# Second layers of the flow network with the data moving through TensorE's column groups

### What does this kernel compute?

```python
def reference(x, ...):                       # x: (4, 64, 256, 256) f32
    xg = x.mean(axis=1, keepdims=True)
    gx, gy = conv(xg, sobel_x, pad=1), conv(xg, sobel_y, pad=1)
    slope = sqrt(gx * gx + gy * gy + 1e-6)
    terrain = tile(concat([xg, slope, gx / (slope + 1e-6), gy / (slope + 1e-6)]), (1, 64, 1, 1))
    h = lrelu(bn_eval(conv(terrain, tfp_w1, tfp_b1), bn1_g, bn1_b))      # 64 channels
    flow_pref_logits = conv(h, tfp_w2, tfp_b2)                           # 1x1, 64 -> 8
    cur = flow_pref_logits
    for _ in range(3):
        w = softmax(cur, axis=1)
        u = concat([w, flow_pref_logits], axis=1)
        d = lrelu(bn_eval(conv(u, fuc_w1, fuc_b1, pad=1), bn2_g, bn2_b)) # 3x3, 16 -> 32
        cur = cur + conv(d, fuc_w2, fuc_b2)                              # 1x1, 32 -> 8
    final_fw = softmax(cur, axis=1)
    convergence = sigmoid(calculate_inflow(final_fw))    # sum of 8 shifted channels
    entropy = -sum(final_fw * log(final_fw + 1e-8), axis=1) / log(8)
    gully, ridge = split(conv(x, carver_w, carver_b, pad=1), 2, axis=1)  # 3x3, 64 -> 128
    return x + conv(concat([x, convergence * gully, entropy * ridge]), fusion_w, fusion_b)
```

### What does the change do?

The operands of the second layers are exchanged. The weights (W2P padded to 32 columns, K2) are stationary, and the activations move, 512 columns at a time. Each such matmul writes 32 partitions of the bank HP, tile j at partitions 32j to 32j+31. Three groups are made per block, each at the end of a slot after the main tile: the four logits tiles, four tiles of rounds 1 and 2, and two tiles of round 0. In the next slot ScalarE copies the bank to KT and adds the bias, and TensorE transposes KT back into OP with four transposes. DVE reads OP as before. The bias additions of GpSimd (`base`) and the semaphores for them are gone. V is gone: DVE writes D and ScalarE's Prelu works in place, and D and HD have four buffers where V, D and HD had two each. CUR has four where it had five, T and ACC one where they had two, and XS has 16 rows where it had 18. The last softmax and everything behind it is four slots later (MAPS_AT, TURN_MAPS_AT, MAIN_AT).

```diff
-SOFT_AT = (9, 22, 35, 48)
+SOFT_AT = (9, 22, 35, 52)
+UPDATE_AT = {1: 22, 2: 35, 3: 51}
 TERRAIN_AT = -3
 FEATURES_AT = 0
 HIDDEN_AT = (1, 3, 5, 7)
 LOGITS_AT = 8
-MAPS_AT = 59
-TURN_MAPS_AT = 62
-MAIN_AT = 65
+MAPS_AT = 63
+TURN_MAPS_AT = 66
+MAIN_AT = 69
+
+
+GROUP_AT = {7: "logits", 2: (1, 2), 5: (0,)}
...
+    def make_group(self, s):
+
+        kind = GROUP_AT.get(s % 8)
+        if kind is None:
+            return None
+        if kind == "logits":
+            b = s // 8
+            return ("logits", b) if 0 <= b < self.NB else None
+        tiles = {}
+        for n, r in enumerate(kind):
+            for g in range(2):
+                p = CONV_AT[r, g]
+                e = p + (s - p) % 8
+                b = (s - e) // 8
+                if 0 <= b < self.NB:
+                    tiles[2 * n + g] = (r, b, g)
+        return ("tiles", tiles) if tiles else None
...
-        V = sb("V", [P, 2, BANK])
-        D = sb("D", [P, 2, BANK])
+        D = sb("D", [P, 4, BANK])
...
-                    n = what[1] * 4 + what[2]
-                    if n >= 2:
-                        act.wait_ge(lg_made, n - 1)
-                    if n == 0:
+                    b, q = what[1:]
+                    if b > 0:
+                        act.wait_ge(hp_made, S.hp_no["group", 8 * b - 1])
+                    elif q == 0:
                         act.wait_ge(t_weights, 1)
-                    nc.scalar.activation(HD[:, n % 2], HP[:], ACT.Prelu, bias=GB[:, 1:2], scale=GB[:, 0:1],
+                    nc.scalar.activation(HD[:, q], HP[:], ACT.Prelu, bias=GB[:, 1:2], scale=GB[:, 0:1],
                                          alpha=0.2).then_inc(hp_read, 1)
...
+            def read_group(s):
+
+                kind, what = S.group[s]
+                lanes, bias = slice(0, P), VEC[:, 9:10]
+                if kind == "tiles":
+                    lanes, bias = slice(min(what) * 4 * FL, (max(what) + 1) * 4 * FL), VEC[:, 8:9]
+                act.wait_ge(hp_made, S.hp_no["group", s])
+                if S.group_no[s] > 1:
+                    act.wait_ge(op_made, S.group_no[s] - 1)
+                nc.scalar.activation(KT[lanes], HP[lanes, :], ACT.Identity, bias=bias[lanes]).then_inc(hp_read, 1)
...
+                if s - 1 in S.group:
+                    read_group(s - 1)
...
-                        if rn > 2:
-                            act.wait_ge(op_made, rn - 2)
-                        nc.scalar.activation(D[:, rn % 2], V[:, rn % 2], ACT.Prelu, alpha=0.2).then_inc(d_made, 1)
+                        nc.scalar.activation(D[:, rn % 4], D[:, rn % 4], ACT.Prelu, alpha=0.2).then_inc(d_made, 1)
...
+                    if rn > 4:
+                        dve.wait_ge(hp_made, taken_by[rn - 4])
+                    nc.vector.scalar_tensor_tensor(D[:, rn % 4], CP[:], GB[:, 2:3], LC[:, (2 * b + g) % 8], ALU.mult,
                                                    ALU.add).then_inc(cp_read, 1)
...
-                    src = OP[:, OWN:2 * OWN].rearrange("p (h c k) -> p c h k", c=2, k=FL)
-                    bias = spread(B1F, [[0, 2], [0, CR], [1, FL]])
-                    nc.vector.tensor_tensor(by_pixel(LE[:]), src, bias, ALU.add).then_inc(lw_made, 1)
+                        dve.wait_ge(exp_in, S.soft_no[0, b - 1])
+                    src = OP[:].rearrange("p (h r) -> p h r", r=4 * FL)[:, :, 0:2 * FL]
+                    src = src.rearrange("p h (c k) -> p c h k", c=2)
+                    nc.vector.tensor_copy(by_pixel(LE[:]), src).then_inc(lw_made, 1)
...
-                        dve.wait_ge(base_made, base_no[r - 1, b])
-                        src = OP[:, 0:OWN].rearrange("p (h c k) -> p c h k", c=2, k=FL)
-                        nc.vector.tensor_tensor(by_pixel(cur(b)), src, by_pixel(cur(b)), ALU.add).then_inc(updated, 1)
+                        first = [j for j, tile in S.group[s - 1][1].items() if tile == (r - 1, b, 0)][0]
+                        src = OP[:, first * P:first * P + OWN].rearrange("p (h c k) -> p c h k", c=2, k=FL)
+                        if r == 1:
+                            was = own("lw", b)
+                            if b >= 4:
+                                dve.wait_ge(exp_in, S.soft_no[3, b - 4])
+                            dve.wait_ge(rows_done["lw"], b + 1)
+                        else:
+                            was = by_pixel(cur(b))
+                            dve.wait_ge(exp_in, S.soft_no[r - 1, b])
+                        nc.vector.tensor_tensor(by_pixel(cur(b)), src, was, ALU.add).then_inc(updated, 1)
...
-            def logits(s):
-
-                before = S.hp.get(s - 1)
-                if before is None or before[0] != "hidden":
-                    return
-                b, q = before[1:]
-                n = 4 * b + q
-                op_free(s)
-                pe.wait_ge(hp_read, S.hp_no[before])
-                for w in range(4):
-                    col = OWN + (w * QPX + 2 * q) * FL
-                    made = nc.tensor.matmul(OP[:, col:col + 2 * FL], HD[:, n % 2, w * P:w * P + P], W2P[:], start=True,
-                                            stop=True)
-                made.then_inc(lg_made, 1)
...
-            def update(s):
-
-                tile = S.conv.get(s - 1)
-                if tile is None or tile[0] == "lc":
-                    return
-                r, b, g = tile
-                rn = S.round_no[tile]
-                op_free(s)
-                pe.wait_ge(d_made, rn)
+            def second_layers(s):
+
+                kind, what = S.group[s]
+                n = S.hp_no["group", s]
+                pe.wait_ge(hp_read, n - 1)
+                if kind == "logits":
+                    for q in range(4):
+                        made = nc.tensor.matmul(HP[32 * q:32 * q + 32, :], W2P[:], HD[:, q], start=True, stop=True)
+                else:
+                    pe.wait_ge(d_made, max(S.round_no[tile] for tile in what.values()))
+                    for j, tile in what.items():
+                        made = nc.tensor.matmul(HP[32 * j:32 * j + 32, :], K2[:], D[:, S.round_no[tile] % 4], start=True,
+                                                stop=True)
+                made.then_inc(hp_made, 1)
+
+            def turn_back(s):
+
+                kind, what = S.group[s]
+                pe.wait_ge(hp_read, S.hp_no["group", s])
+                op_free(s + 1)
+                lo, hi = (0, 4) if kind == "logits" else (min(what), max(what) + 1)
+                lanes = slice(32 * lo, 32 * hi)
                 for w in range(4):
-                    col = g * P + w * 4 * FL
-                    made = nc.tensor.matmul(OP[:, col:col + 4 * FL], D[:, rn % 2, w * P:w * P + P], K2[:], start=True,
-                                            stop=True)
+                    if kind == "logits":
+                        dst = OP[:, w * P:w * P + P]
+                    else:
+                        dst = OP[:].rearrange("p (j n) -> p j n", n=P)[:, lo:hi, w * 32:w * 32 + 32]
+                    made = nc.tensor.transpose(dst, KT[lanes, w * P:w * P + P], ID[lanes, lanes])
                 made.then_inc(op_made, 1)
...
                 turn(s + 1)
-                logits(s)
-                update(s)
+                if s - 1 in S.group:
+                    turn_back(s - 1)
                 if s in S.hp:
                     hp(S.hp[s])
                 m = S.tile_at(s)
                 if m is not None:
                     main(m)
+                if s in S.group:
+                    second_layers(s)
```

More of the change, by code:

```diff
@@ L95, in __init__ @@
         self.hp, self.hp_no = {}, {}
+        self.group, self.group_no = {}, {}
         self.chunk = {}
@@ L98, in __init__ @@
         for k in range(1, self.bands):
-            at = 64 * k - 96
+            at = 64 * k - 92
             for c in range(2 * CCHUNKS):
@@ L126, in __init__ @@
                 hp = ("maps", mb)
-            k = (s + 30) // 64
-            if (s + 30) % 64 == 0 and 0 < k < self.bands:
+            k = (s + 28) // 64
+            if (s + 28) % 64 == 0 and 0 < k < self.bands:
                 hp = ("mean", k)
@@ L132, in __init__ @@
                 self.hp_no[hp] = len(self.hp_no) + 1
+            group = self.make_group(s)
+            if group is not None:
+                self.group[s] = group
+                self.group_no[s] = len(self.group_no) + 1
+                self.hp_no["group", s] = len(self.hp_no) + 1
+    def make_group(self, s):
[14 more added lines that the diff above has]
+        return ("tiles", tiles) if tiles else None
     def block_at(self, s, at):
@@ L138, in band_at @@
     def band_at(self, s, at):
-        k, rest = divmod(s - at + 30, 64)
+        k, rest = divmod(s - at + 28, 64)
         return k if rest == 0 and 0 < k < self.bands else None
@@ L155, in slots, with program @@
         return range(self.first, self.last + 1)
-def program(nc, B, x, vec, tfp1, w2p, mask, fuc1, fuc2, b1f, b2f, carver, wfgr, wfx, ident, ce, out):
```

(75 more changed lines are left out.)

5 lines of the change are left out of this document (removed).

### Where does the old version spend its time?

How to read it: one execution, slowest core, us unless ns; L and a number is a source line. 1 busy time by engine, 2 the same in 40 slices (tenths; PEclk the granted TensorE clock), 3 DMA queues, 4 the chain that set the end, 5 groups by cost and what they waited for, 6 DMA issues and landing times.

```text
span 3391.1 us, 53347 instructions
## 1 busy us (share of the span) xinstructions
PE 3213.7 (95%) x16568; PEld 2536.8 (75%) x16568; DVE 2645.4 (78%) x4573; ACT 2429.2 (72%) x3879; POOL 1899.2 (56%) x2816
## 2 busy tenths in 40 slices
PE   0788999999999999999999999999999999999988
PEld 0556777777777777777777777777777787777766
DVE  5146888888888888888888888888888877888887
ACT  1346777777777777777777777787777777777665
POOL 3555566556656556565665566566554444454443
PEclk9978999999999999999999999999999999999999
DMA  5323555555554655555555555556544444545554
GB/s 143 104 58 89 124 121 124 123 126 118 132 119 113 142 123 122 118 130 124 118 128 122 123 122 132 118 114 141 123 101 98 106 105 98 109 104 115 108 120 102
DMA packets 282758, 394.78 MB, mean 116 GB/s; under 512 B 32704, under 2 KB 257584, under 8 KB 257808
## 3 DMA queue, kind: packets, MB, share of 16 engines
q1 hardware_dynamic: 280800, 388.82, 51.1%
q10 hardware_dynamic: 1680, 2.54, 0.3%
HBM read 278.84 MB, written 69.21 MB: 103 GB/s over the span
## 4 chain that ended last, share of the span: by engine, by line
PE 81%; DVE 6%; ACT 2%; issue 1%; DMA 0%; SPq 0%; POOL 0%; ACTq 0%; DVEq 0%; POOLq 0%
PE PP L1084 28%; PE CP L1034 11%; PE PP L1086 9%; PE OP L1048 9%; PE TP L1065 6%; PE OP L1022 5%; PE PX L1078 3%; PE PP L1088 3%; PE PP L1087 3%; PE HP L988 2%; DVE PX L860 1%; PE HP L984 1%; DVE T L857 1%; DVE XO L910 1%; DVE XS L936 1%
## 5 line engine op out<-in xcount | busy, mean ns | idle before, releaser
L623 POOL TENSOR_TENSOR XL<-XO,XH 64x774 fp32r<-64x774 f32 x384 | 705.6, 1837 | 867.7 <-ACT XH L722 848.3
L1084 PE MATMUL PP<-XL,WA 128*128 128x512 f32 x4608 | 1165.8, 397 | 0.0
L1084 PEld LDWEIGHTS PP<-XL,WA 128*128 128x128 f32 x4608 | 873.3, 190 | 196.9
L731 ACT ACTIVATE SZ<-PX 64x512 f32<-64x512 f32 x512 | 304.7, 595 | 457.5 <-DVE PX L860 452.9
L1034 PE MATMUL CP<-WT,K 128*128 128x512 f32 x1024 | 546.0, 616 | 55.2 <-ACT WT L737 29.1
L857 DVE SCALAR_TENSOR_TENSOR T<-PP,cbias,CB 128x512 f32<-128x512 f32 x512 | 378.1, 738 | 273.9 <-PE PP L1088 270.2
L1086 PE MATMUL PP<-XH,WB 128*128 128x512 f32 x1536 | 443.2, 396 | 0.0
L860 DVE SCALAR_TENSOR_TENSOR PX<-PX,VEC,T 128x512 f32<-128x512 f32 x512 | 388.5, 759 | 18.1
L1048 PE MATMUL OP<-K,D 128*128 128x32 f32 x3072 | 394.6, 272 | 4.2 <-ACT D L760 4.1
L910 DVE TENSOR_TENSOR XO<-PX,SZ 64x512 f32<-64x512 f32 x512 | 350.0, 684 | 48.7 <-ACT SZ L731 32.7
L1048 PEld LDWEIGHTS OP<-K,D 128*128 128x128 f32 x3072 | 378.9, 194 | 11.7 <-issue 11.2
(11 more groups left out here) (148 smaller groups left out, 4884.8 us busy)
## 6 DMA issues: line engine op xcount, KB each, us to landing
CB<-ce_maps SPq DMA_DIRECT2D x256, 512.0 KB, 6.4
XO<-in_x SPq DMA_DIRECT2D x120, 576.0 KB, 5.9
out<-XO SPq DMA_DIRECT2D x128, 512.0 KB, 4.2
XC<-in_x SPq DMA_DIRECT2D x112, 512.0 KB, 4.4
HW<-E SPq DMA_DIRECT2D x512, 56.0 KB, 2.0
HW<-E SPq DMA_DIRECT2D x512, 7.5 KB, 2.0
HL<-LE SPq DMA_DIRECT2D x128, 56.0 KB, 5.6
LC<-in_x SPq DMA_DIRECT2D x5, 1024.0 KB, 11.6
```

The costliest lines, as they stand in the source:

```text
L623: nc.gpsimd.tensor_tensor(XL[0:C, lines], XF[:, lines], XH[0:C, lines].bitcast(f32), ALU.subtract).then_inc(lo_made, 1)
L1084: nc.tensor.matmul(acc[:], WA[:, tap], XL[:, o + dr:o + dr + 2, dc:dc + W], start=(tap == 0), stop=False)
```

### How fast was the old version?

| | before |
|---|---|
| time, median of 3 | 3400.87 us (3397.27 to 3404.55) |
| profiled execution: its time, its span | 3392.86 us, 3391.1 us |
| PE busy | 3213.7 us (95%), 16568 instructions |
| PEld busy | 2536.8 us (75%) |
| DVE busy | 2645.4 us (78%) |
| ACT busy | 2429.2 us (72%) |
| POOL busy | 1899.2 us (56%) |
| chain that ended last | PE 81%, DVE 6%, ACT 2% |

### What was predicted before the run?

The prediction took TensorE to bound the kernel where the change acts. With 77 us less over 64 blocks and about 10 us more for the lead-in, it forecast 3325 us, range 3155 to 3515 us.

### Faster or slower?

Run time stayed within half a per cent, up by 0.5%.

The kernel after takes 3413.55 us (median of 8 runs, 3404.24 to 3420.56) against 3395.99 us before (8 runs, 3391.33 to 3404.55): ratio 1.005, 95% interval 1.0034 to 1.0066. The profiled execution has a span of 3402.4 us.

What follows compares the result with a forecast made beforehand.

Steps and rivals of the forecast that it cites:

- TensorE bounds the kernel before: Where the change acts, TensorE was taken as busy throughout a 49 us window, against DVE's 39.85 and ACT's 37.63 us.
- How far the column groups overlap: Second-layer matmuls: a tile's first pass runs beside the previous tile's second; 13 passes, 5.6 us a block, 77 us saved overall.
- the branch called full overlap: Second-layer matmuls: all tiles of a group run at once, six passes, 2.6 us; 4.2 us less per block, 270 us.
- The branch in which the column groups do not overlap: Second-layer matmuls and transposes take 9.8 against 8.1 us a block, 109 us more, about 3515 us; chance of slower 0.28.
- The longer lead-in: Before the first main tile: four more slots at some 3 us each, about 10 us added.
- what TensorE sheds goes into the time: In the eight-slot block, whatever TensorE sheds or gains changes the kernel's time; 1.2 us less a block, 77 us over 64.
- ScalarE's copies are off the path: Three more copies of a 512-column bank on ScalarE, 0.6 us each, off the path at 37.63 of 49 us.

### Why was the prediction wrong?

The kernel was forecast to take 3325 us, by TensorE shedding 77 us of work (270 us if the column groups overlapped fully), with nothing against it but a lead-in longer by 10 us. (These terms add up to 3401 - 77 + 10 = 3334 us, 9 us above the forecast.) It took 3413.55 us, 0.5% more than the 3395.99 us before.

- **That TensorE bounds the kernel before: right.** With half of the short matmuls of the second layers left out and nothing else changed (the relieved kernel below), the kernel took 3176.94 us, ratio 0.9353: 217 us less time for 267 us less of TensorE's busy time.
- **How far the column groups overlap: too little was assumed.** The prediction put 5, 5 and 3 passes of 0.43 us for the three groups of a block, 5.6 us. The trace after shows 1.0 us for a group of four tiles and 0.99 us for one of two, 3.0 us in all. With 1.2 us of transposes and 0.3 us more for the first-layer matmuls behind the groups, TensorE shed an estimated 3.6 us a block, 230 us, close to the branch called full overlap; its busy time fell by 213 us. The Trainium skill, page "TensorE: Matmul & The Clock Gate", section "Measured speedup vs the span model", gives 2.38x for three column tiles of 32 columns with 512 moving ones; this trace has four such f32 tiles at 3.4 times the rate of one after the other (4 x 0.85 / 1.00), and no run has three.
- **The branch in which the column groups do not overlap: refuted**, although the time came out on its side. The kernel is slower with TensorE less busy, 88% of the span in place of 95%. That the prediction had a way to a slower kernel in its range is no merit of its account: the slower kernel came by another way.
- **The longer lead-in: small, as assumed.** The first main tile starts at 319.9 us in place of 315.5 us, 4.4 us later, where 10 us had been put down.
- **That what TensorE sheds goes into the time, and that ScalarE's copies are off the path: this is the step that failed.** TensorE's busy time fell by 213 us and its idle time rose by 225 us. The forecast added up busy times and asked of each engine only whether it was full. None is, with 39.4 us of DVE and 39.3 us of ScalarE in 49 us. The work as such is cheap: three copies a block of the size of KT (ScalarE's new copy of a group's results, ahead of the transposes back), added to the relieved kernel and waited for by nobody, moved it from 3176.94 to 3195.11 us. What costs is where they stand and what they wait for. The page "TensorEngine Tiling (Array Packing)" of the Trainium skill, section "PSUM Bottleneck", warns that after a fourfold speedup of TensorE the copies out of PSUM may become the bottleneck; here it was not their work, by these 18 us, but their place in ScalarE's order.
- **What took the gain, first part: the places of the late stages.** The change moves the last softmax and everything behind it by four slots, half a period. I had read this as a lead-in of 10 us. It changes which work meets in a slot: in slot 0 ScalarE now has the copies of x and a table load of 1.28 us ahead of LC, its copy of the first layer's result, for which TensorE waits 114.2 us (17.1 us before). The relieved kernel with copies goes from 3195.11 to 3330.82 us by these new places (and one buffer of T in place of two), 136 us, with the wait for LC at 153.9 us. Setting the maps and the main tiles eight slots later than before in place of four, to their old phase, did not undo it: the kernel took 3598.4 us. By its trace the last softmax, which stayed where it was, and the maps then fell together on DVE. No run tests this alone. TensorE waited up to 4.5 us at a time for D, and more than half of the added time, 109 us, was its own instructions running more slowly, at a granted clock of 0.944 in place of 0.982.
- **What took the gain, second part: the loop of the groups.** A group waits for a D (the first layer's activations) made in the same slot by DVE and ScalarE, and ScalarE's next slot begins with the copy KT, which waits for the group. With these waits cut and all instructions kept the kernel after took 3320.23 us, 93 us less. Each side alone gave 47 us (D) and 83 us (the copy), each taken as 3413.55 less the median of its run.

The main cause of the outcome is the new order of the stages and the waits that came with it, not the new matmuls: new places of the late stages, 136 us in the relieved kernel, and the groups' waits, 93 us in the kernel after. A rough sum: 3396 us, less 201 us for the relieved TensorE, copies included (3396 to 3195), plus 136 us for the new places, leaves 83 us to the kernel after (3331 to 3414), where cutting the groups' waits put them at 93 us. The sum is not exact. The relieved kernel has 267 us less of TensorE's busy time than the kernel before, and the kernel after 213 us less, so a part of the 83 us is TensorE's own work and the two costs overlap. Within the first part, the table load ahead of LC is only a piece: with the Exp put behind LC the whole kernel took 3384.99 us, 28.6 us less, and 0.4% less than before (ratio 0.9964).

What stays open: which pair of stages costs most within the 136 us, since the last softmax and the maps were always moved together or the softmax not at all; and what the shared bank HP costs. A group writes this bank and must wait until ScalarE has read HD (the hidden layer's activations) out of it. With the groups' three waits for data cut, waits of 34.5 and 22.3 us for HD stood there; with the maps and main tiles four slots later as well, 164.6 us. No kernel with a bank of its own for the groups was run.

### What carries over to other kernels?

In a kernel where each engine walks a fixed list of slots with one or two buffers between them, an engine with a fifth of its time free can still hold the others up: add up each engine's work slot by slot, not over the period, and look at what stands ahead of the one copy that another engine waits for. A stage moved by half a period is a change of its own and is to be measured alone. When a matmul is reordered so that its result needs one more trip through another engine, make that trip start from data of an earlier slot, or it ties the queues together; here the work of the extra copies cost 18 us and the waits around them 93 us. And look at the granted clock when a schedule gets worse than its waits explain: gaps of TensorE can make its next instructions slower too.

### What did the runs show of the hardware?

- Four f32 matmuls of 32 columns each, K = 128 and 512 columns moving, in the four column groups, held TensorE for 1.00 us; two held it for 0.99 us; a full-width one holds it for 0.85 us. A matmul over all columns right behind them took 0.96 us in place of 0.85 us; behind idle time of 1.54 us it took 0.93 us (2034.74 to 2035.67).
- The overlap covers both f32 passes of a tile: the assumption had been that they would stand in one another's way, which would be 2.1 us for four tiles.
- With the maps and the main tiles a further four slots later (the kernel of 3598.4 us), a group of two tiles behind 3.70 us of idle time held TensorE for 1.85 us in place of 0.99 us, in a stretch of 5 us whose granted clock was 0.56. In the kernel after, gaps of 1.28 and 1.54 us stand in a stretch (2000 to 2049 us) with a granted clock of 1.00.
